# Products of field pairs in three pieces of 64 columns, in two runs of matmuls for each group

## The edit

The products go in three pieces of 64: pairs across field groups of the first half (with 13 single fields), pairs within groups of both halves, pairs across of the second half. The first run of a group does the first two pieces into two banks, the second the third piece alone; each is copied by itself. Five products of the last field become further columns of `bd` (32 instead of 27). `move_gx` issues another list of transfers, `MOVES` of them; the last 13 pieces of `z2_part` wait for it too. The order on TensorE and ScalarE follows. Cut to its core:

```diff
+PIECE = 64
+LONE = HALF - 1
+LONE_ROWS, LONE_W, LONE_COLS = (0, 3), 8, (3, 8)
+NLONE = LONE_COLS[1] - LONE_COLS[0]
+E_HIGH = 4
+E_LOW = HALF - E_HIGH
-COLS = FIELDS + 1
+COLS = C_LONE + NLONE
+ARRAYS = [[(0, 0), (0, 1), (1, 0), (1, 1)], [(2, 0), (2, 1)]]
+MOVES = 2 * HALF + NLONE + 2
+SUM_ORDER = [*range(0, HALF), *range(2 * HALF, N_PIECES), *range(HALF, 2 * HALF)]
+MOVED_FROM = HALF + OWN_SLOTS
-        MOVED = 16 * (HALF + 1)
+        MOVED = 16 * MOVES
             def move_gx(t):
...
-                places = [gx[p], tt[p][:, SLOT_ONE[1], :], tt[p][:, SLOT_ONE[0], :]]
-                for i, place in enumerate(places):
-                    row, end = GX_FIRST[i], GX_FIRST[i] + GX[i]
-                    while row < end:
-                        d, a = row // HALF, row % HALF
-                        count, at = min(HALF - a, end - row), GX_AT[i] + row - GX_FIRST[i]
-                        sp.dma_start(place[at:at + count, :],
-                                     tt[p][E_AT + a:E_AT + a + count, S_E + d, :]).then_inc(gx_ready[p], 16)
-                        row += count
+                moved = [(gx[p][b * E_LOW:(b + 1) * E_LOW, :], tt[p][0:E_LOW, S_E + b, :]) for b in range(HALF)]
+                moved += [(tt[p][PIECE + b * E_HIGH:PIECE + (b + 1) * E_HIGH, SLOT_ONE[1], :],
+                           tt[p][E_AT:PIECE, S_0 + 1 + b, :]) for b in range(HALF)]
+                moved += [(gx[p][HALF * E_LOW + j:HALF * E_LOW + j + 1, :],
+                           tt[p][ONE_X:ONE_X + 1, S_E + HALF + j, :]) for j in range(NLONE)]
+                (low, low_rows, _), (high, high_rows, _) = lone_rows()
+                moved += [(tt[p][low_rows[0]:low_rows[1], S_1 + low[0]:S_1 + low[1], :],
+                           tt[p][0:E_LOW, S_E + HALF:S_E + HALF + NLONE, :]),
+                          (tt[p][high_rows[0]:high_rows[1], S_1 + high[0]:S_1 + high[1], :],
+                           tt[p][E_AT:PIECE, S_E:S_E + NLONE, :])]
+                for to, of in moved:
+                    sp.dma_start(to, of).then_inc(gx_ready[p], 16)
...
+            def lone_products(t):
+                e = et[t % 2]
+                dve.wait_ge(et_done, 3 * t + 2)
+                nc.vector.tensor_tensor(
+                    e[:, :, C_LONE:COLS], e[:, :, C_B + LONE_COLS[0]:C_B + LONE_COLS[1]],
+                    e[:, :, C_B + LONE:C_B + HALF].broadcast_to([P, DIM, NLONE]), ALU.mult).then_inc(et_done, 1)
...
-            def triples_out(t, g, n):
+            def triples_out(t, g):
...
+                parts = [(0, 0, P, 0, S_0, C_ONE, HALF + 1), (0, PIECE, PIECE, PIECE, S_1, 0, HALF),
+                         (1, 0, PIECE, 0, S_1, 0, HALF + 1),
+                         (0, 0, BLOCK, 2 * BLOCK, S_OWN, own, OWN_SLOTS),
+                         (0, 0, BLOCK, 3 * BLOCK, S_OWN, own + OWN_SLOTS, OWN_SLOTS),
+                         (1, kept, BLOCK, 0, S_OWN, C_B + own, OWN_SLOTS),
+                         (1, kept, BLOCK, BLOCK, S_OWN, C_B + own + OWN_SLOTS, OWN_SLOTS),
+                         (1, 0, BLOCK, 0, S_E, C_B, HALF + NLONE), (0, BLOCK, BLOCK, BLOCK, S_E, C_LONE, NLONE)]
...
-            def triples(t, g, n):
+            def triples(t, g):
...
-                for j in range(GR):
-                    r = g * GR + j
-                    for first, end in ((0, ARRAY), (ARRAY, ROWS[n])):
-                        for u in range(QUADS // SIDE):
+                for n in range(2):
+                    wait(pe, t_copied[n], GROUPS * t + g)
+                    for j in range(GR):
+                        r = g * GR + j
+                        for piece, u in ARRAYS[n]:
+                            rows, first = slice(u * ARRAY, (u + 1) * ARRAY), piece % 2 * PIECE
                             last = nc.tensor.matmul(
-                                ps_t[n][first:end, u * SIDE:(u + 1) * SIDE, j * COLS:(j + 1) * COLS],
-                                prod[h][rows, r - h * HR, BASE[n] + first:BASE[n] + end],
+                                ps_t[n][first:first + PIECE, u * SIDE:(u + 1) * SIDE, j * COLS:(j + 1) * COLS],
+                                prod[h][rows, r - h * HR, PIECE_AT[piece]:PIECE_AT[piece] + PIECE],
                                 bd[p][rows, r, :, :], start=True, stop=True)
-                last.then_inc(t_done[n], 1)
+                    last.then_inc(t_done[n], 1)
...
             def z2_part(t, lo, hi):
...
-                    nc.tensor.matmul(z2_ps, cw[:, i, :], tt[p][:, pieces[i][1], :],
+                    if i == MOVED_FROM:
+                        pe.wait_ge(gx_ready[p], MOVED * (t // 2 + 1))
+                    c = SUM_ORDER[i]
+                    nc.tensor.matmul(z2_ps, cw[:, c, :], tt[p][:, pieces[c][1], :],
                                      start=(i == 0), stop=(i == N_PIECES - 1))
...
             for s in range(2, TILES):
-                triples(s, 0, 0)
...
+                triples(s, 0)
+                if s == 2:
+                    pick_rows(3, 0)
+                elif s + 1 < TILES:
                     pick_rows(s + 1, 1)
...
                 top1(s - 2)
...
+                triples(s, 1)
+                if s == 2:
+                    pick_rows(3, 1)
+                top2(s - 2)
+                z2_part(s - 1, 0, MOVED_FROM // 2)
+                triples(s, 2)
+                z2_part(s - 1, MOVED_FROM // 2, MOVED_FROM)
                 if s + 2 < TILES:
                     pick_rows(s + 2, 0)
...
+                triples(s, 3)
                 top3(s - 2)
...
+                z2_part(s - 1, MOVED_FROM, N_PIECES)
                 z1_part(s - 1)
```

More of the change, by code:

```diff
@@ L39 @@
 KEPT = KL + KLU
[L40 to L50, removed]
-COLS = FIELDS + 1
+PIECE = 64
[4 more added lines that the diff above has]
+E_LOW = HALF - E_HIGH
+E_AT = PIECE - E_HIGH
+ONE_X = E_LOW
+W_AT = [PIECE, PIECE + BLOCK]
+ONE_W = W_AT[0] + WITHIN
+V_AT = [KEPT, ONE_X + 1]
+KEPT_AT = [0, PIECE - KEPT]
+CROSS = [[(KEPT_AT[0], (L0, U0), (K0, L0)), (KEPT_AT[0] + KL, (U0, V0), (K0, U0)), (V_AT[0], (V0, HALF), (K0, V0))],
+         [(KEPT_AT[1], (L0, U0), (K0, L0)), (KEPT_AT[1] + KL, (U0, V0), (K0, U0)), (V_AT[1], (V0, LONE), (K0, V0)),
+          (V_AT[1] + (LONE - V0) * V0, (LONE, HALF), LONE_ROWS)]]
+assert V_AT[0] + (HALF - V0) * V0 == E_AT and CROSS[1][3][0] + LONE_ROWS[1] == KEPT_AT[1]
+PIECE_AT = [0, 2 * PIECE, PIECE]
+PAIRS = 3 * PIECE
 C_ONE, C_B = HALF, HALF + 1
+C_LONE = FIELDS + 1
+COLS = C_LONE + NLONE
 AT_HALF = [0, C_B]
@@ L73 @@
 SPEC = [TERMS[0], TERMS[1], TERMS[2] + KEPT, TERMS[3] + KEPT]
-AT_OWN = E_AT
-AT_FH = AT_OWN + WITHIN
+AT_FH = P
 COMMON = AT_FH + HALF * HALF
@@ L90 @@
 SAMPLE_W = 512 // SIDE
[L93 to L96, removed]
+ARRAYS = [[(0, 0), (0, 1), (1, 0), (1, 1)], [(2, 0), (2, 1)]]
+GX_ROWS = HALF * E_LOW + NLONE
+MOVES = 2 * HALF + NLONE + 2
+ONE_B_ROWS = PIECE + HALF * E_HIGH
+Z1_ROWS = [P, ONE_B_ROWS, GX_ROWS]
 RING = 5
 YS = 4
-CROSS = [(0, (L0, U0), (K0, L0)), (KL, (U0, V0), (K0, U0)), (KEPT, (V0, HALF), (K0, V0))]
 def group(q):
@@ L117, in within_row, with w_row, lone_rows @@
         row += (b - a) * (b - a + 1) // 2
+def w_row(n, q):
+    return W_AT[n] + within_row(q)[0] + (1 if n == 1 and q == LONE else 0)
+def lone_rows():
+    return [((0, NLONE), (0, E_LOW), (E_HIGH, HALF)), ((NLONE, 2 * NLONE), (0, E_HIGH), (0, E_HIGH))]
 def others(g):
@@ L146, in build @@
         et = [sb(f"et{p}", [P, DIM, COLS]) for p in range(2)]
-        bd = [sb(f"bd{p}", [P, DIM, SIDE, COLS]) for p in range(2)]
         side = sb("side", [P, SIDE])
         w2t = sb("w2t", [P, FIELDS, P])
+        bd = [sb("bd0", [P, DIM, SIDE, COLS]),
+              w2t[:, :, :].rearrange("p x h -> p (x h)")[:, 0:DIM * SIDE * COLS].rearrange(
+                  "p (r i s) -> p r i s", i=SIDE, s=COLS)]
         prod = [sb(f"prod{h}", [P, HR, PAIRS]) for h in range(2)]
@@ L459, in dense_weights, with slot_rows @@
                 nc.vector.tensor_copy(wt1d[last_part, :], wd[last_part]).then_inc(s_wparts, 1)
+            def slot_rows(d0, d1, at, count):
+                rows = cb_all[:, :, d0:d1, at[0]:at[0] + count]
+                partition, half, slots, one = [list(d) for d in rows.ap]
+                return bass.AP(tensor=rows.tensor, offset=rows.offset,
+                               ap=[partition, [half[0] + at[1] - at[0], half[1]], slots, one])
             def fold_within(second):
                 for q in range(HALF):
-                    row, p0 = within_row(q)
+                    p0 = within_row(q)[1]
                     count = q - p0 + 1 - second
                     if count:
-                        o = cb_all[:, :, :, row:row + count]
+                        o = slot_rows(0, HALF, [w_row(n, q) for n in range(2)], count)
                         if second:
@@ L473, in fold_across @@
             def fold_across(second):
[L474 to L477, removed]
+                lone_w = (w_row(1, LONE) - 1, (LONE, HALF), (LONE_W, LONE_W + 1))
+                for n in range(2):
```

(189 more changed lines are left out.)

35 lines of the change are left out of this document (7 added, 28 removed).

## The computation

```python
e = stack([tbl_f[ids[:, f]] for f in range(26)], axis=1)      # 2048 x 26 x 32
x1 = einsum('bik,bjk,hij->bhk', e, e, W1) + b1                # h = 128
x2 = einsum('bik,bjk,hij->bhk', x1, e, W2) + b2
z = concatenate([x1, x2], axis=1).sum(-1)                     # 2048 x 256
h = maximum(concatenate([z, dense_ctx], 1) @ W_top1 + b_top1, 0)
h = maximum(h @ W_top2 + b_top2, 0)
y = h @ W_top3
```

## Where the time went without the edit

| | us |
|---|---|
| time, median of 3 runs | 483.44 (483.11 to 484.85) |
| the profiled execution | 482.07, span 479.9 |
| TensorE busy | 437.0 (91%) |
| VectorE busy | 339.3 (71%) |
| ScalarE busy | 292.8 (61%) |
| GpSimd busy | 301.1 (63%) |

### Its profile

The page is one execution under the profiler, slowest core; times in us unless marked ns, Lnnn a source line. Parts: engine busy times, 40 slices in busy tenths (PEclk is TensorE's granted clock), DMA queues, the critical chain, the costliest instruction groups (busy, mean ns, idle before and its releaser), DMA issues.

```text
span 479.9 us, 25535 instructions
## 1 busy us (share of the span) xinstructions
PE 437.0 (91%) x11169; PEld 401.9 (84%) x11169; DVE 339.3 (71%) x1460; ACT 292.8 (61%) x791; POOL 301.1 (63%) x295
## 2 busy tenths in 40 slices
PE   3855736799999999999999999999999999999997
PEld 2535636698999999999999999998999999999996
DVE  7967899979678686769676868595877769654000
ACT  2843456643575767485857676674767585869542
POOL 5887787777777777777777777777777750000000
PEclk9996696989999999999999999999999999999999
DMA  8801001412112121111111121111121100000000
GB/s 289 298 12 15 13 10 16 126 42 44 17 20 41 20 44 19 43 17 23 40 23 40 22 39 21 42 22 40 21 40 21 43 16 10 5 9 8 7 8 2
DMA packets 20910, 19.07 MB, mean 40 GB/s; under 512 B 7952, under 2 KB 19632, under 8 KB 20672
## 3 DMA queue, kind: packets, MB, share of 16 engines
q1 hardware_dynamic: 10848, 11.24, 7.7%
q0 software_dynamic: 9216, 4.74, 6.6%
q10 hardware_dynamic: 736, 1.47, 0.9%
HBM read 16.00 MB, written 0.04 MB: 33 GB/s over the span
## 4 chain that ended last, share of the span: by engine, by line
PE 78%; DVE 9%; POOL 4%; issue 3%; ACT 2%; SPq 2%; DMA 2%; DVEq 0%
PE ps_t L846 28%; PE ps_z L873 21%; PE ps_s L859 11%; PE ps L908 6%; POOL gathered L385 4%; PE ps L898 3%; PE ps L899 3%; SPq L344 2%; DVE prod L563 2%; DVE one_hot L399 2%; DVE prod L569 2%; PE ps L915 2%; PE ps_z L883 1%; DVE late L482 1%; ACT tt L672 1%
## 5 line engine op out<-in xcount | busy, mean ns | idle before, releaser
L385 POOL DMA_INDIRECT gathered<-in_tbl,idx_all x288 | 300.3, 1043 | 90.3 <-issue 87.4
L672 ACT ACTIVATE tt<-ps_t 32x96 f32<-32x96 f32 (+5 forms) x528 | 201.1, 381 | 123.7 <-PE ps_t L846 107.7
L846 PE MATMUL ps_t<-bd,prod 64*64 64x54 f32 (+1 forms) x8192 | 158.1, 224 | 18.9 <-issue 12.5
L846 PEld LDWEIGHTS ps_t<-bd,prod 64*64 64x64 f32 (+1 forms) x8192 | 141.5, 134 | 35.1 <-issue 22.9
L873 PE MATMUL ps_z<-tt,cw 128*128 128x128 f32 x928 | 122.9, 283 | 0.7 <-ACT late L736 0.7
L873 PEld LDWEIGHTS ps_z<-tt,cw 128*128 128x128 f32 x928 | 110.2, 193 | 4.5 <-issue 1.1
L563 DVE TENSOR_TENSOR prod<-et,ps_e 128x16 f32<-128x16 f32 (+3 forms) x832 | 94.5, 190 | 0.0
L569 DVE TENSOR_TENSOR prod<-et,ps_e 128x256 f32<-128x256 f32 (+2 forms) x192 | 81.8, 480 | 1.1
L557 DVE COPY prod<-et 128x208 f32<-128x208 f32 x32 | 9.0, 281 | 85.1 <-PE ps_t L846 81.6
L859 PE MATMUL ps_s<-hot_table,one_hot 125*128 125x96 bf16 x1216 | 60.8, 212 | 8.7 <-DVE one_hot L399 3.7
L859 PEld LDWEIGHTS ps_s<-hot_table,one_hot 125*128 125x128 bf16 x1216 | 57.2, 101 | 11.2 <-DVE one_hot L399 4.0
(11 more groups left out here) (110 smaller groups left out, 227.1 us busy)
## 6 DMA issues: line engine op xcount, KB each, us to landing
gathered<-in_tbl,idx_all POOLq DMA_INDIRECT x288
ids_b<-hot_ids SPq DMA_DIRECT2D x14, 256.0 KB
late<-tt SPq DMA_DIRECT2D x144, 6.5 KB
w2t<-in_w2t SPq DMA_DIRECT2D x2, 832.0 KB, 12.8
tt<-in_hot SPq DMA_DIRECT2D x1, 1280.0 KB, 13.0
late<-in_wt ACTq DMA_DIRECT2D x2, 512.0 KB
gathered<-in_wa SPq DMA_DIRECT2D x1, 840.0 KB, 6.7
tt<-in_wb SPq DMA_DIRECT2D x1, 840.0 KB, 8.7
```

The lines of the kernel that those rows point to most:

```text
L385: pool.indirect_dma_start(out=gathered[:, b, f * DIM:(f + 1) * DIM], out_offset=None, in_=tables[f], in_offset=bass.IndirectOffsetOnAxis(a ...
L672: return nc.scalar.activation(dst, src, ACT.Copy)
L846: last = nc.tensor.matmul(ps_t[n][first:end, u * SIDE:(u + 1) * SIDE, j * COLS:(j + 1) * COLS], prod[h][rows, r - h * HR, BASE[n] + first: ...
```

## On the chip

Slower: a run takes 12.8% more time than it did.

The kernel became slower: 546.16 us (median of 10 runs, 540.82 to 552.96) against 483.26; the ratio is 1.128, with a 95% interval of 1.123 to 1.132. The forecast was 517 us, 498 to 535. The profiled execution took 540.22 us, with a span of 538.4. Medians are of all runs; the ratios leave out the runs that were more than 1.5% above the fastest of their kernel.

The account below looks back on a forecast made before the run. A SyncE-TensorE loop of 52 us per two tiles was to bound the kernel: sixteenth moves begin at 113 + 7 x 52 = 477, then 24 moves, 1.9 landing, 3.4 z2, 8 end: 514 us span, 517 timed, range 498 to 535.

Parts of the forecast that it names:

- Triples save 0 to 2.3 us a tile: TensorE's triples, eight runs of 1.14 us a tile: the third piece takes 0.57 to 1.14 us, saving 0 to 2.3 us.
- 33 transfers issue in 24 us: SyncE's move_gx: 33 transfers a tile, not 14, at least 0.636 us each plus 0.04 between, about 24 us against 11.
- A loop over two tiles: SyncE and TensorE: landing 1.84 us, TensorE work about 25, copies about 2, then 24 of moves; 52 us for two tiles.
- The end: After the sixteenth tile's moves: 1.9 us landing, 3.4 for z2's 13 pieces, 8 to the end.
- The strongest way to the other side: SyncE's short moves issue in 0.42 us; moves take 15 us a tile, TensorE paces, 460 us; chance of faster 0.04.

## Looking back

### Why the prediction was wrong

The direction was right, and so was the place: SyncE's 33 transfers a tile instead of 14. The size was not. 546 us were measured, 517 forecast, 535 at most. The main cause of the loss is the number of transfers: with the same rows moved by 5 transfers a tile the changed kernel took 463.1 us, 20 less than the kernel before, and with 14 of the 33 alone, the rest left out, 480.2.

- *Triples save 0 to 2.3 us a tile.* In that range, near its lower end. A group went from 2 x 1.14 us to 2.08, that is 0.8 us a tile; if the run of two pieces kept its 1.14 us, the third alone takes 0.94, nearly as much. In the time of the tiles it does not show while the number of transfers is that of before: with 14 a tile the 14 full tiles (first triples of tile 2 to the last z1 of tile 14) took 349.3 us, against 348.6 in the kernel before. With 5 transfers they took 339.1, and began 7.4 us earlier than in the kernel before; that holds the smaller number of transfers as well as the triples.
- *33 transfers issue in 24 us.* Right: 22.6. A transfer of nine rows issued in 0.70 us, one of four in 0.585, and one of 117 rows still in about 0.84: the price is mostly for the transfer, not for the rows.
- *A loop over two tiles: landing, a tile of TensorE work of about 25 us, copies, 28.5 us in all, and 24 us of moves between; 52 us for two tiles.* Its mechanism is there where nothing disturbs it: behind 400 us the moves begin every 23.1 to 25.4 us, and 25.8 to 27.4 us lie between the end of one tile's moves and the start of those of the tile after the next (28.5 forecast). The term that failed is the 25 us of TensorE work, which was taken as untouched by the transfers. In the eight tiles from 117.8 to 352.4 us TensorE took 29.3 us each, and only 3.8 us in all of that were waits for a landing; with 5 transfers a tile takes 24.2. The sixteenth tile's moves began at 500.3 us, not at 477: 23 of the 24 us by which the span (538.4) missed the forecast one (514).
- *The end: landing 1.9, 13 pieces 3.4, 8 to the last instruction.* About right: 15.6 us from the last issue against 13.3.
- *The strongest way to the other side: short transfers issue in 0.42 us.* They did not; a transfer of one row cost 0.62 with its gap.

What took the place of the failed term: TensorE itself was slowed while the transfers were issued, whether it waited for them or not. In places its triples fall into bits of a few records each, with about 0.3 us of idle time before each bit that the profile calls "issue". With 28 further transfers a tile that TensorE does not wait for, put behind the 5 that matter, the kernel took 515.6 us: 52 us more, with one wait of 2.5 us for a landing, in the last tile. Between 105 and 400 us nothing that the profile shows kept its TensorE waiting. Its 14 full tiles took 386.8 us, those with 5 transfers 339.1. The kernel before, with nothing changed but its moves cut into 33, took 556.2.

In the changed kernel the slowing and the waits for a landing share the loss. Against the run with 5 transfers, which has no wait for a landing, its span is 75.8 us longer (538.4 against 462.6); such waits are 36.5 us. The full tiles begin 14.4 us later (a wait of 12.5 stands there), take 389.2 us instead of 339.1, which is 50.1 more (15.4 of it waits for a landing), and the end is 11.3 us longer (a wait of 8.6). So some 35 of the 50 us in the full tiles have no such wait in front of them.

How the transfers slow TensorE is open. The bits keep time with SyncE: each of the four from 161.43 to 163.31 us begins 0.05 to 0.10 us behind the start of one of SyncE's issues, which follow each other every 0.63 us there. In the kernel with the 28 further transfers the nine bits from 234.85 to 239.86 begin 0.04 to 0.06 us behind SyncE's.

The queue q8 brings TensorE's instructions, as far as the traces show it: it carried 1.43 MB in the kernel before and 1.16 MB in the changed one, for 22,338 and 18,242 records of TensorE (matmuls and loads of weights): 64 bytes for each, both times. By the trace's packets it brings 16 KB at a time, every 4.6 us (median) before. In the changed kernel no such packet began between 156.2 and 166.8 us nor between 191.8 and 204.2, and in both gaps the triples fall into bits; with 5 transfers the longest gap between 105 and 400 us was 7.6 us, with the 28 further ones 13.1. But these gaps do not show that instructions came late. TensorE began 247 and 272 records in the two of the changed kernel, and between any two packets of this kernel 262 in the median, so the packets may be far apart only because TensorE was slow. The Trainium skill, "Runtime: NRT & Kernel Launch", section Instruction fetch mechanics, has each engine fetch its stream through a DMA queue of its own in blocks of 16 KiB, and calls the cost of crossing a block's end mostly hidden. The traces agree on the 16 KB; whether it stayed hidden here no run shows. "DMA: Bandwidth & Descriptors" of the Trainium skill, section SWDGE vs HWDGE vs iDMA, says that transfers started by the scalar, sync or gpsimd engine run on the same 16 DMA engines and interleave. No run here shows that instruction packets were held up there: one took 1.0 us (median) in the changed kernel and with 5 transfers alike.

To this comes the clock. In the changed kernel's stretches of 164.3 to 171.1 and 195.0 to 201.8 us, each behind some three us of bits, the granted clock was 0.50, and sixteen z2 records took 3.4 to 3.8 us instead of 1.95. With 5 transfers it stayed at 1.00 from 105 to 400 us.

That the bits come only beside GpSimd's gathers is likely and not tried: the last gather was issued at 390.5 us, and behind 400 us 33 transfers a tile went on in the changed kernel without one bit. Nor was the wait of z2's last pieces tried without the wait of z1, nor the kernel before with its own 14 moves merged.

### What to carry to other kernels

Count the transfers, not the bytes: each cost 0.6 to 0.8 us of its queue, and 117 rows in one cost hardly more than nine (0.84 us against 0.70). Where an engine runs thousands of short instructions, look for records of it that come in bits with "issue" before them; many small transfers on another engine's queue can be the cause even if that engine does not wait for them. Before a wait loop is added up from rows, ask whether the work in it keeps its length when the transfers are there.

### What had not been expected

- 28 transfers a tile of at most nine rows of 512 bytes, which TensorE does not wait for, made the kernel 52 us slower (463.1 to 515.6), with the DMA engines 16 to 18% busy.
- A transfer of 9 x 13 rows to 117 partitions issued in about 0.84 us, against 0.70 for nine rows, and the changed kernel with its moves merged is 4% faster than the kernel before. That is not the coarse triples' gain alone: with 14 transfers a tile, the number of before, the ratio was 0.990, so most of it came with fewer transfers.
- In the stretches looked at, the bits of TensorE's work begin in step with SyncE's issues of short transfers, 0.04 to 0.10 us behind their starts.
